# A grouped convolution in blocks of 16 positions, with one stationary operand for both batches

## The chip, the cores and the metric

The kernel runs on one NeuronCore of a Trainium2 chip. The metric is the device time of one execution in microseconds (us). The engines are TensorE (PE; its weight loads are listed apart as PEld), VectorE (DVE), ScalarE (ACT), GpSimd (POOL) and SyncE (SP), which issues the transfers.

## What is computed

The input x has 64 batches of 64 channels and 1024 positions. Two blocks are added to it one after the other:

```
x = x + L0_ffn(L0_cond(x, cond))     # a mixed 1x1 convolution, then a routed layer with low-rank experts
x = x + L1_ffn(L1_cond(x, cond, s))  # a grouped convolution, then a layer with softmax-weighted experts

L1_cond: out = conv_general_dilated(x, weight, window_strides=(1,), padding=[(4, 4)], feature_group_count=4)
         # 64 channels in 4 groups of 16, 9 taps
         out = out + (c @ c_weight.T)[:, :, None] + bias[None, :, None]
L1_ffn:  result = x @ W.T + b;  q = x @ Wq.T;  k = x @ Wk.T       # over the 1024 positions
         w = softmax(sum(q * k) / sqrt(32));  h = x @ A.T
         return result + sum over experts of w * (h @ Bm.T)
```

## The kernel before

The 4096 rows (batch, channel) are cut into 32 tiles of 128 rows, two batches each. The kernel has two phases. Phase A runs the first block over all tiles and spills its rows, since the routing needs counts over all rows. Phase B (PE: `phase_b`, line 1397) runs the rest tile by tile. Between them lies a changeover in which the last three tiles of phase A and tiles 0 to 2 of phase B are interleaved by hand.

Every fp32 product is done as three products of float32r parts: high x high, high x low, low x high (`split_product`, lines 1205 to 1207). In the convolution, the high and low weights lie side by side, so that one product of the high windows covers both and a second one adds the low windows.

Every engine has its own program and runs it in the order written; semaphores tie them. For tile t of phase B, TensorE runs, in this order: the first output products of tile t (`second`, k = 0 and 1: queries and keys), between them a transpose and the low-rank product of tile t+2 (`tw_turn`, `lora_first`); the first half of the convolution of tile t+1; half of output product k = 2; the second half of that convolution; the rest of k = 2, in it a transpose of the expert operand (line 1439); k = 3; and the expert product (line 1445).

VectorE runs for tile t: `tw_low(t+2)`, `x1_add(t+2)` (line 1044: the row of the next tile), `experts(t)` (lines 1149 to 1162), `conv_read_low(t+1)`, `hw_low(t)` (line 1169, the low part of the expert operand, for which TensorE waits), `gates(t+3)`, `z_low(t+2)`, `y_out(t)` (line 1177). ScalarE makes the high parts in the same order: `tw_high`, `q_copy`, `soft_exp`, `conv_high`, `hw_high`, `z_high`.

The convolution reads `z`: 16 channels of a group times 8 phases of position on the 128 partitions, and per batch and group a row of 129 positions i, each standing for 8 neighbouring positions. For a block of 8 output positions two windows are needed, i and i+1. So each of the 8 (batch, group) rows gives two stationary operands of 128 columns, `high[:, b, m:m + P]`, m = 0, 1, and the same two for the low parts. That makes 32 products and 32 weight loads a tile (lines 1346 and 1347): 16 with 256 columns and 16 with 128. The results of one batch (half h) fill two PSUM banks: banks 2 and 3 for h = 0, banks 0 and 1 for h = 1.

`z_high` (line 791) and `z_low` (line 1069) split `z` in two instructions each. `conv_read_low` reads a half in two instructions: line 1089 adds the bias to the one part, line 1092 adds the other part; both cover all 128 partitions and 512 elements. ScalarE rounds the result (`conv_high`, line 798), VectorE takes the rest (line 1096), and these two are the stationary operands of the output products.

In the changeover, TensorE starts phase B once line 1096 is done for tile 0. VectorE interleaves the read-out of tile 0 with the last evictions of phase A (line 910) and with the splits of the last weight chunks (`split_lo`, line 877). SyncE issues chunk N1+6 after a spill that waits for the last of these evictions. ScalarE splits that chunk (line 666) before `tw_high(2)` (line 777), which TensorE's low-rank product of tile 2 needs.

Of the kernel before, what the change touches and what calls it, by code (L numbers as in the profile page):

```python
# [25 lines left out]
P = 128  # L26
B, C, D = 64, 64, 1024
J = D // P
# [4 lines left out]
GRP, GC = 4, 16  # L33
# [14 lines left out]
OUT1 = 1664  # L48
# [8 lines left out]

S = J
W = P + 1
ZW = W + 1  # L60
BG = 2 * GRP

ALU = mybir.AluOpType
ACT = mybir.ActivationFunctionType
# [6 lines left out]
def program(nc, a, out):  # L71
    with ExitStack() as ctx:
        def sb(name, shape, dt=F32):
            return ctx.enter_context(nc.sbuf_tensor(name, shape, dt))
# [14 lines left out]
        def f32(ap):  # L89
            return ap.bitcast(F32)  # L90

        def positions(u, h):
# [4 lines left out]
        weights = sb("weights", [P, J * OUT1 * 2], F32R)  # L97
# [5 lines left out]
        part_h, part_l = part[:, 0, 0:BG * ZW], part[:, 1, 0:BG * ZW]  # L103
# [5 lines left out]
        zh = part_h.rearrange("p (b w) -> p b w", w=ZW)  # L109
        zl = part_l.rearrange("p (b w) -> p b w", w=ZW)  # L110
        Z0 = 3 * 2 * OUT1
        z0h, z0l = (weights[:, Z0 + s * BG * ZW:Z0 + (s + 1) * BG * ZW].rearrange("p (b w) -> p b w", w=ZW)
                    for s in range(2))
        whole = sb("whole", [P, J, P])
        z = sb("z", [P, BG, W])
        xo = sb("xo", [P, 2, D])
# [49 lines left out]
        hw = mixf[:, 320:448].rearrange("p (e r) -> p e r", e=E)  # L166
        hw_h = sb("hw_h", [P, P], F32R)
        hw_l = sb("hw_l", [P, P], F32R)

        ps = psum("ps", [P, 8, 512])  # L170
        BY0, BM0, BC = (4, 5, 7), (1, 2, 3), (0, 6)
# [135 lines left out]
        def at(t, n):  # L307

            return isinstance(t, int) and t == n
# [50 lines left out]
        def _(sp):  # L360
# [64 lines left out]
            def counts(*values):  # L425

                return [v if isinstance(v, int) else sp.snap(v) for v in values]
# [12 lines left out]
                    sp.dma_start(x1_round[u, h], src[:, q]).then_inc(x1_out[h], 16)  # L440

            def z_load(t, u):
                out_done, split_before = counts(t * 16 + 16, t * 2)
# [91 lines left out]
                load_row(t, u)  # L535

            def next_bias(t, u):
                read_before, = counts(t * 2 - 2)
# [114 lines left out]
        def _(act):  # L653
# [125 lines left out]
            def z_high(t):  # L779
                if at(t, 0):  # L780
                    act.wait_ge(main_done[1], TILES)
                if at(t, 1):
                    act.wait_ge(mix_done[2], TILES)
                high = z0h if at(t, 0) else zh
                for h in range(2):
                    if h == 0:
                        act.wait_ge(z_in, t * 32 + 32)
                        if later(t, 2):
                            act.wait_ge(conv_done, t * 2)
                    q = slice(GRP * h, GRP * h + GRP)  # L790
                    act.activation(high[:, q, 0:W], z[:, q, :], ACT.Copy).then_inc(z_hi, 1)

            def conv_high(t, u):
                for h in range(2):
                    act.wait_ge(conv_read, t * 2 + h + 1)
                    if h == 0 and later(t, 2):
                        act.wait_ge(y_done, t * 2 - 2)
                    act.activation(lhs_h[:, u, :, 64 * h:64 * h + 64], whole[:, :, 64 * h:64 * h + 64],  # L798
                                   ACT.Copy).then_inc(cv_hi, 1)

            def q_copy(t):
                act.wait_ge(q_done, t + 1)
# [56 lines left out]
        def _(dve):  # L859
# [202 lines left out]
                dve.tensor_tensor(tw_l, ps[:, tw_bank(t), 0:P], f32(tw_h), ALU.subtract).then_inc(tw_lo, 1)  # L1062

            def z_low(t):
                high, low = (z0h, z0l) if at(t, 0) else (zh, zl)
                for h in range(2):
                    dve.wait_ge(z_hi, t * 2 + h + 1)
                    q = slice(GRP * h, GRP * h + GRP)
                    dve.tensor_tensor(low[:, q, 0:W], z[:, q, :], f32(high[:, q, 0:W]), ALU.subtract).then_inc(z_lo, 1)

            def conv_read_low(t, u, it):

                if at(t, 0):
                    for k in range(2):
                        dve.wait_ge(x1_out[k], 16)
                    dve.wait_ge(xb_ready, 2)
                for h in range(2):
                    dve.wait_ge(conv_done, t * 2 + h + 1)
                    if h == 0:
                        dve.wait_ge(bias_ld[u], it * 16 + 16)  # L1080
# [4 lines left out]
                    parts = ps[:, pair0:pair0 + 2, :].rearrange("p k (g s n) -> p (k g) s n", g=2, s=2)  # L1085
                    part = [parts[:, :, s].rearrange("p g (r o) -> p g r o", r=J) for s in range(2)]
                    dst = whole[:, :, 64 * h:64 * h + 64].rearrange("p r (g o) -> p g r o", g=GRP)
                    add = bias_in[:, u, 64 * h:64 * h + 64].rearrange("p (g o) -> p g o", g=GRP)
                    dve.tensor_tensor(dst, part[0], add[:, :, None, :].to_broadcast([P, GRP, J, GC]),  # L1089
                                      ALU.add).then_inc(conv_part, 1)  # L1090
                    dve.wait_ge(conv_part, t * 2 + h + 1)
                    dve.tensor_tensor(dst, part[1], dst, ALU.add).then_inc(conv_read, 1)  # L1092
                for h in range(2):
                    dve.wait_ge(cv_hi, t * 2 + h + 1)
                    q = slice(64 * h, 64 * h + 64)
                    dve.tensor_tensor(lhs_l[:, u, :, q], whole[:, :, q], f32(lhs_h[:, u, :, q]),
                                      ALU.subtract).then_inc(cv_lo, 1)

            y_low(T3, 0)
# [102 lines left out]
        def _(pe):  # L1202
# [121 lines left out]
            def lora_first(t):  # L1324
                pe.wait_ge(tw_hi, t + 1)
                pe.wait_ge(tw_lo, t + 1)
                if later(t, 1):
                    if at(t, 1):
                        pe.wait_ge(x1_ready, 2)
                    else:  # L1330
                        pe.wait_ge(conv_read, t * 2 - 2)
                for h in range(2):
                    q = slice(512 * h, 512 * h + 512)
                    split_product(ps[:, BP0[h], :], (tw_h, tw_l), (lb0_h[:, q], lb0_l[:, q])).then_inc(lora0, 1)

            def conv(t, h):
                high, low = (z0h, z0l) if at(t, 0) else (zh, zl)
                pe.wait_ge(z_lo, t * 2 + 1 + h)
# [12 lines left out]
            def second(t, u, k, j0, j1, done=None):  # L1351
# [108 lines left out]
def laid_out(v):  # L1460
# [29 lines left out]
    a["w1"] = np.concatenate(cols1, axis=1).reshape(P, J, OUT1)  # L1490
# [5 lines left out]
    for s in range(S):  # L1496
        for m in range(2):
            for r in range(J):
                tap = s + J * m - r
                if 0 <= tap < TAPS:  # L1500
                    band[:, s, m, :, r, :] = w[:, :, :, tap].transpose(2, 0, 1)
# [16 lines left out]
```

## Time and profile before

| | before |
|---|---|
| median of 3 runs | 1289.77 us (1289.06 to 1290.28) |
| the profiled execution | 1290.04 us |
| its span, first to last instruction | 1288.3 us |
| TensorE busy | 1279.4 us, 99% |
| VectorE busy | 714.7 us, 55% |
| ScalarE busy | 280.4 us, 22% |
| GpSimd busy | 239.1 us, 19% |

The profile is of one execution. A busy share is a mean over stages. Products on TensorE are pipelined, and the ends shown are modelled: the distance between two starts tells what a product costs, not its duration. Phase A takes about the first 470 us, the changeover lies at about 470 to 530 us, and the rest is phase B, tile after tile.

### The profile page before, as it was taken

What the parts mean: (1) busy time and instruction counts of PE and PEld (TensorE: products, weight loads), DVE (VectorE), ACT (ScalarE), POOL (GpSimd) and SP (SyncE); (2) the same over time, 40 slices, a digit from 0 to 9 for tenths busy, and PEclk for the clock granted to TensorE, in tenths of its full rate; (3) what the DMA queues carried; (4) which work ended last, traced back from release to release, by engine and by line L of the source; (5) the groups of instructions that cost most, each with busy time, mean ns of one, the idle gap of its engine ahead of it and who ended that gap; (6) DMA issues with size and microseconds to landing.
All of it is one profiled execution on the core that took longest, in us unless ns stands there. A gap on an engine that the chain in (4) does not pass through costs nothing.

```text
span 1288.3 us, 20752 instructions
## 1 busy us (share of the span) xinstructions
PE 1279.4 (99%) x7223; PEld 1193.6 (93%) x7223; DVE 714.7 (55%) x1727; ACT 280.4 (22%) x515; POOL 239.1 (19%) x173
## 2 busy tenths in 40 slices
PE   9999999999999999999999999999999999999998
PEld 8999999999999998989889889988988988988997
DVE  6887877767777776634434444444443444344432
ACT  6323322222322234211111111111111111111110
POOL 2344522232322330001001001001100100100100
PEclk9999999999999999999999999999999999999999
DMA  8245433333333357434223323322422322342310
GB/s 292 91 133 182 147 114 109 120 128 114 118 109 112 104 195 236 121 88 119 72 71 115 91 69 104 104 69 88 119 70 84 113 80 69 106 102 70 91 47 33
DMA packets 83735, 141.55 MB, mean 110 GB/s; under 512 B 6641, under 2 KB 52081, under 8 KB 83697
## 3 DMA queue, kind: packets, MB, share of 16 engines
q1 hardware_dynamic: 83696, 141.06, 36.1%
q8 instruction: 22, 0.36, 0.1%
q14 instruction: 17, 0.13, 0.0%
HBM read 88.59 MB, written 52.45 MB: 109 GB/s over the span
## 4 chain that ended last, share of the span: by engine, by line
PE 92%; DVE 4%; DMA 1%; issue 1%; POOL 0%; ACT 0%; SPq 0%; DVEq 0%; POOLq 0%; ACTq 0%
PE ps L1205 28%; PE ps L1207 27%; PE ps L1206 27%; PE ps L1346 6%; PE ps L1347 2%; DMA staging<-in_w 1%; DMA z<-in_cpack 0%; DVE weights L877 0%; DVE row L910 0%; POOL mixw L581 0%; DVE part L902 0%; DVE mix_hl L887 0%; PE ps L1439 0%; DVE mixs L884 0%; PE ps L1322 0%
## 5 line engine op out<-in xcount | busy, mean ns | idle before, releaser
L1205 PE MATMUL ps<-weights,lhs_h 128*128 128x512 f32 (+2 forms) x1408 | 498.4, 354 | 0.8 <-issue 0.8
L1207 PE MATMUL ps<-weights,lhs_l 128*128 128x512 f32 (+2 forms) x1408 | 490.2, 348 | 0.0
L1206 PE MATMUL ps<-weights,lhs_h 128*128 128x512 f32 (+2 forms) x1408 | 489.1, 347 | 0.0
L1205 PEld LDWEIGHTS ps<-weights,lhs_h 128*128 128x128 f32 x1408 | 264.8, 188 | 23.9 <-issue 1.1
L1207 PEld LDWEIGHTS ps<-weights,lhs_l 128*128 128x128 f32 x1408 | 264.3, 188 | 20.8
L1206 PEld LDWEIGHTS ps<-weights,lhs_h 128*128 128x128 f32 x1408 | 264.7, 188 | 20.1
L645 POOL TENSOR_TENSOR xo<-row,wsum 128x512 f32<-128x512 f32 x60 | 76.8, 1306 | 662.4 <-DMA out_x<-xo 662.4
L1205 PE MATMUL ps<-weights 128*128 128x396 f32 x384 | 133.0, 346 | 0.0
L1206 PE MATMUL ps<-weights 128*128 128x396 f32 x384 | 132.3, 344 | 0.0
L1207 PE MATMUL ps<-weights 128*128 128x396 f32 x384 | 132.2, 344 | 0.0
L1177 DVE TENSOR_TENSOR xo<-ps,xo 128x512 f32<-128x512 f32 x64 | 43.1, 691 | 148.3 <-PE ps L1207 148.2
L1346 PE MATMUL ps<-conv_hl,part 128*128 128x256 f32 x496 | 117.4, 327 | 0.0
L1347 PE MATMUL ps<-conv_hl,part 128*128 128x128 f32 x496 | 110.6, 223 | 0.0
L681 ACT ACTIVATE part<-ps 128x396 fp32r<-128x396 f32 x96 | 48.2, 502 | 244.7 <-PE ps L1207 244.5
L1347 PEld LDWEIGHTS ps<-conv_hl,part 128*128 128x128 f32 x496 | 94.7, 191 | 1.4
L1346 PEld LDWEIGHTS ps<-conv_hl,part 128*128 128x128 f32 x496 | 93.7, 189 | 1.2
L598 POOL TENSOR_TENSOR row<-row,biased 128x788 f32<-128x788 f32 x31 | 62.9, 2028 | 139.4 <-DMA row<-in_xr 117.1
L902 DVE TENSOR_TENSOR part<-ps,part 128x396 fp32r<-128x396 f32 x96 | 54.5, 567 | 51.2 <-ACT part L681 49.5
L1089 DVE TENSOR_TENSOR whole<-ps,bias_in 128x512 f32<-128x512 f32 x64 | 44.0, 688 | 69.9 <-PE ps L1347 69.9
L798 ACT ACTIVATE lhs_h<-whole 128x512 fp32r<-128x512 f32 x64 | 40.5, 633 | 173.1 <-DVE whole L1092 173.1
L1205 PEld LDWEIGHTS ps<-weights 128*128 128x128 f32 x384 | 73.0, 190 | 0.5 <-issue 0.3
L1207 PEld LDWEIGHTS ps<-weights 128*128 128x128 f32 x384 | 72.7, 189 | 0.0
(151 smaller groups left out, 1436.0 us busy)
## 6 DMA issues: line engine op xcount, KB each, us to landing
row<-spill SPq DMA_DIRECT2D x30, 576.0 KB, 4.3
xo<-in_xt SPq DMA_DIRECT2D x32, 512.0 KB, 3.8
z<-x_round SPq DMA_DIRECT2D x64, 256.0 KB, 5.3
out_x<-xo SPq DMA_DIRECT2D x31, 512.0 KB, 2.7
x_round<-row SPq DMA_DIRECT2D x60, 256.0 KB, 2.0
row<-in_xr SPq DMA_DIRECT2D x31, 394.0 KB, 3.2
spill<-row SPq DMA_DIRECT2D x31, 394.0 KB, 4.0
staging<-in_w SPq DMA_DIRECT2D x8, 832.0 KB, 6.6
```

Source lines behind the costliest of these rows:

```text
L598: pool.tensor_tensor(dst, dst, biased[:, BANK0:OUT0], ALU.add).then_inc(row_ready12, 1)
L645: pool.tensor_tensor(natural[:, PAD * (1 - h):PAD * (1 - h) + J // 2, :], src[:, q].rearrange("p (s i) -> p s i", i=P), b1bc[:, q].rearran ...
L681: act.activation(yh[:, slot, :], ps[:, BY0[slot], 0:BANK0], ACT.Copy).then_inc(y_hi[k], 1)
L798: act.activation(lhs_h[:, u, :, 64 * h:64 * h + 64], whole[:, :, 64 * h:64 * h + 64], ACT.Copy).then_inc(cv_hi, 1)
L902: dve.tensor_tensor(yl[:, slot, :], ps[:, BY0[slot], 0:BANK0], f32(yh[:, slot, :]), ALU.subtract).then_inc(y_lo[k], 1)
L1089: dve.tensor_tensor(dst, part[0], add[:, :, None, :].to_broadcast([P, GRP, J, GC]), ALU.add).then_inc(conv_part, 1)
L1177: dve.tensor_tensor(o, ps[:, BQ[2 + h], :], o, ALU.add).then_inc(y_read, 1)
L1205: pe.matmul(out_ap, lhs[0], rhs[0], start=first, stop=False, skip_group_check=True)
L1206: pe.matmul(out_ap, lhs[0], rhs[1], start=False, stop=False, skip_group_check=True)
L1207: return pe.matmul(out_ap, lhs[1], rhs[0], start=False, stop=last, skip_group_check=True)
L1346: pe.matmul(dst, high[:, b, m:m + P], both, start=(m == 0), stop=False, skip_group_check=True)
L1347: mm = pe.matmul(dst[:, 0:P], low[:, b, m:m + P], conv_hl[:, m, g, 0, :], start=False, stop=(m == 1), skip_group_check=True)
```

## The change

The convolution works on blocks of 16 output positions. For such a block three windows are needed, at every second position: w, w+2, w+4, ... for w = 0, 1, 2. A stationary operand has 64 such blocks of both batches. Window 1 serves both halves k of the block, window 0 only the first and window 2 only the second. Per group that is one high product of 512 columns and two of 256, and one low product of 256 columns (two runs of 128, with 128 between them in PSUM) and two of 128. A half h is now two groups of both batches.

The windows have to lie contiguous, so `z_high` writes six instructions of 256 elements from every second element of `z`, and `z_low` five of 256 and two of 128 (tile 0: four and four). The room is found in `part`, `mix_hl` and `ones`, which phase B does not use, and for tile 0 in `weights`, `hw_h`, `hw_l` and `mix_hl`. The results lie on the partitions by (batch, block) and the two halves of the block in the columns, so the read-out goes in pieces of 64 partitions: for each half h, four instructions of 64x256 for the first part and four for the second, which move partitions 64 b to 64 k. The counters of the semaphores are raised to match. On the host, the rows of `w1` are put in another order and the two bands of the convolution weights change places.

```diff
+        def window_sets(t, part_of):
+            places = first if isinstance(t, int) and t == 0 else ahead
...
+        def windows_of_z(g, w):
+            return z[:, :, :].rearrange("p (b g) w -> p g b w", b=2)[:, g, :, w:w + P - 1:2]
...
             def z_high(t):
...
-                    act.activation(high[:, q, 0:W], z[:, q, :], ACT.Copy).then_inc(z_hi, 1)
+                    for w in range(3):
+                        act.activation(high[h, w][1].rearrange("p (g b i) -> p g b i", g=2, b=2),
+                                       windows_of_z(slice(2 * h, 2 * h + 2), w), ACT.Copy).then_inc(z_hi, 2)
...
             def z_low(t):
...
-                    dve.tensor_tensor(low[:, q, 0:W], z[:, q, :], f32(high[:, q, 0:W]), ALU.subtract).then_inc(z_lo, 1)
+                    for w in range(3):
+                        dve.wait_ge(z_hi, t * 12 + h * 6 + w * 2 + 2)
+                        both, flat = low[h, w]
+                        if flat is not None:
...
+                            dve.tensor_tensor(whole_set[0], windows_of_z(slice(2 * h, 2 * h + 2), w), f32(whole_set[1]),
+                                              ALU.subtract).then_inc(z_lo, 2)
+                            continue
+                        for g in range(2):
...
+                            dve.tensor_tensor(columns(both[g]), windows_of_z(2 * h + g, w),
+                                              f32(columns(high[h, w][0][g])), ALU.subtract).then_inc(z_lo, 1)
...
             def conv_read_low(t, u, it):
...
-                    dve.tensor_tensor(dst, part[0], add[:, :, None, :].to_broadcast([P, GRP, J, GC]),
-                                      ALU.add).then_inc(conv_part, 1)
-                    dve.wait_ge(conv_part, t * 2 + h + 1)
-                    dve.tensor_tensor(dst, part[1], dst, ALU.add).then_inc(conv_read, 1)
+                    for b in range(2):
+                        for k in range(2):
+                            q, to = slice(64 * b, 64 * b + 64), slice(64 * k, 64 * k + 64)
+                            dve.tensor_tensor(where_to[to, b], parts[q, :, k, 0],
+                                              add[to, b, :, None, :].to_broadcast([64, 2, J, GC]),
+                                              ALU.add).then_inc(conv_part, 1)
+                    dve.wait_ge(conv_part, t * 8 + h * 4 + 4)
+                    for b in range(2):
+                        for k in range(2):
+                            q, to = slice(64 * b, 64 * b + 64), slice(64 * k, 64 * k + 64)
+                            dve.tensor_tensor(where_to[to, b], parts[q, :, k, 1], where_to[to, b],
+                                              ALU.add).then_inc(conv_read, 1)
...
             def conv(t, h):
...
-                for g in range(GRP):
-                    b = GRP * h + g
-                    dst = ps[:, (BP1, BP0)[h][g // 2], (g % 2) * 256:(g % 2) * 256 + 256]
-                    for m in range(2):
-                        both = conv_hl[:, m, g, :, :].rearrange("p s n -> p (s n)")
-                        pe.matmul(dst, high[:, b, m:m + P], both, start=(m == 0), stop=False, skip_group_check=True)
-                        mm = pe.matmul(dst[:, 0:P], low[:, b, m:m + P], conv_hl[:, m, g, 0, :], start=False,
-                                       stop=(m == 1), skip_group_check=True)
+                for g in range(2):
+                    dst = ps[:, (BP1, BP0)[h][g], :].rearrange("p (k s n) -> p k s n", k=2, s=2)
+                    both = conv_hl[:, :, 2 * h + g, :, :]
+                    for w, out_k, rows in ((1, slice(0, 2), slice(0, 2)), (0, slice(0, 1), slice(1, 2)),
+                                           (2, slice(1, 2), slice(0, 1))):
+                        pe.matmul(dst[:, out_k], high[h, w][0][g], both[:, rows], start=(w == 1), stop=False,
+                                  skip_group_check=True)
+                        mm = pe.matmul(dst[:, out_k, 0, :], low[h, w][0][g], both[:, rows, 0, :], start=False,
+                                       stop=(w == 2), skip_group_check=True)
                 mm.then_inc(conv_done, 1)
```

## Rows read from the trace of the kernel before

**Rows 1.** Page, parts 1 and 2: busy engines, TensorE's granted clock.

```profile
PE 1279.4 (99%) x7223; PEld 1193.6 (93%) x7223; DVE 714.7 (55%) x1727; ACT 280.4 (22%) x515; POOL 239.1 (19%) x173
...
PEclk9999999999999999999999999999999999999999
```

**Rows 2.** Timeline, PE, one late tile: start us, us, line, out<-in.

```profile
756.85 0.28 PE L1346 MATMUL ps<-conv_hl,part 128*128 128x256 f32 x1
756.97 0.22 PE L1347 MATMUL ps<-conv_hl,part 128*128 128x128 f32 x1
757.03 0.34 PE L1346 MATMUL ps<-conv_hl,part 128*128 128x256 f32 x1
...
758.65 0.45 PE L1205 MATMUL ps<-weights,lhs_h 128*128 128x512 f32 x1
...
781.55 0.28 PE L1346 MATMUL ps<-conv_hl,part 128*128 128x256 f32 x1
```

**Rows 3.** Timeline, PEld, same tile: a half of the convolution's loads.

```profile
761.58 0.19 PEld L1346 LDWEIGHTS ps<-conv_hl,part 128*128 128x128 f32 x1
...
763.19 0.19 PEld L1205 LDWEIGHTS ps<-weights,lhs_h 128*128 128x128 f32 x1
```

**Rows 4.** Timeline, PE, same tile: wide products, first and last of a run.

```profile
768.22 0.39 PE L1205 MATMUL ps<-weights,lhs_h 128*128 128x512 f32 x1
...
771.63 0.39 PE L1205 MATMUL ps<-lora_b,hw_h 128*128 128x512 f32 x1
...
778.03 0.31 PE L1205 MATMUL ps<-weights,lhs_h 128*128 128x320 f32 x1
```

**Rows 5.** DVE: timeline of small instructions; of line 890 also min/median/max ns.

```profile
757.12 0.43 DVE L1149 TENSOR_TENSOR staging<-ps,mixw 128x256 f32<-128x256 f32 x1 [2.89 <-PE ps L1207]
...
257.93 0.47 DVE L890 TENSOR_TENSOR mix_hl<-mixs,mix_hl 64x64 fp32r<-64x64 f32 x2
...
L890 DVE TENSOR_TENSOR mix_hl<-mixs,mix_hl x64: 216/220/224, 27.4 to 449.4; 64x64 fp32r<-64x64 f32 x64
```

**Rows 6.** Timeline, DVE, changeover: read-out of tile 0, splits.

```profile
494.49 0.68 DVE L1089 TENSOR_TENSOR whole<-ps,bias_in 128x512 f32<-128x512 f32 x1
...
497.13 1.48 DVE L1096 TENSOR_TENSOR lhs_l<-whole,lhs_h 128x512 fp32r<-128x512 f32 x2
...
513.59 1.89 DVE L877 TENSOR_TENSOR weights<-staging,weights 128x1664 fp32r<-128x1664 f32 x1
515.39 1.28 DVE L1044 TENSOR_TENSOR row<-ps,row 128x512 f32<-128x512 f32 x2
...
523.62 0.28 DVE L1169 TENSOR_TENSOR hw_l<-ps,hw_h 128x128 fp32r<-128x128 f32 x1
```

**Rows 7.** Timeline, DVE and ACT, late tile.

```profile
759.72 0.69 DVE L1089 TENSOR_TENSOR whole<-ps,bias_in 128x512 f32<-128x512 f32 x1
...
763.45 0.69 DVE L1089 TENSOR_TENSOR whole<-ps,bias_in 128x512 f32<-128x512 f32 x1 [2.31 <-PE ps L1347]
...
772.61 1.30 DVE L1177 TENSOR_TENSOR xo<-ps,xo 128x512 f32<-128x512 f32 x2 [4.73 <-PE ps L1207]
...
765.84 1.15 ACT L791 ACTIVATE part<-z 128x516 fp32r<-128x516 f32 x2
```

**Rows 8.** Timeline, PE, changeover.

```profile
498.82 0.38 PE L1205 MATMUL ps<-weights,lhs_h 128*128 128x320 f32 x1 [0.78 <-issue]
...
510.76 0.47 PE L1205 MATMUL ps<-lora_b,mix_hl 128*128 128x512 f32 x1 [1.32 <-ACT mix_hl L777]
...
515.87 0.31 PE L1205 MATMUL ps<-weights,lhs_h 128*128 128x320 f32 x1
...
524.70 0.39 PE L1205 MATMUL ps<-lora_b,hw_h 128*128 128x512 f32 x1
```

**Rows 9.** Timeline, SP and ACT, changeover: issue and use of a weight chunk.

```profile
501.89 3.29 SPq L364 DMA_DIRECT2D staging<-in_w x2
...
508.58 1.59 ACT L666 ACTIVATE weights<-staging 128x1664 fp32r<-128x1664 f32 x1 [2.98 <-DMA staging<-in_w]
```

More of the change, by code:

```diff
@@ L168, in program, with columns, of_groups @@
         hw_l = sb("hw_l", [P, P], F32R)
+        ahead = [part[:, n // 4, n % 4 * 256:n % 4 * 256 + 256] for n in range(8)] + \
+                [mix_hl[:, n, :, :].rearrange("p s n -> p (s n)") for n in (1, 2, 3)]
+        first = [weights[:, Z0 + n * 256:Z0 + n * 256 + 256] for n in range(10)]
+        split_ahead = [ones[:, :], part[:, 0, 1024:1024 + P]]
+        split_first = [hw_h[:, :], hw_l[:, :]], [weights[:, Z0 + 2560:Z0 + 2560 + P], mix_hl[:, 0, 0, :]]
+        def window_sets(t, part_of):
+            places = first if isinstance(t, int) and t == 0 else ahead
+            halves = split_first if isinstance(t, int) and t == 0 else [split_ahead]
+            sets = {}
+            for h in range(2):
+                for w in range(3):
+                    n = part_of * 6 + h * 3 + w
+                    if n < len(places):
+                        whole_set = places[n]
+                        sets[h, w] = [whole_set[:, 0:P], whole_set[:, P:2 * P]], whole_set
+                    else:
+                        sets[h, w] = halves[n - len(places)], None
+            return sets
+        def columns(flat):
+            return flat.rearrange("p (b i) -> p b i", b=2)
+        def windows_of_z(g, w):
+            return z[:, :, :].rearrange("p (b g) w -> p g b w", b=2)[:, g, :, w:w + P - 1:2]
+        def of_groups(tokens, h):
+            return tokens[:, :, :].rearrange("p j (b t) -> p j b t", b=2)[:, :, :, 32 * h:32 * h + 32]
         ps = psum("ps", [P, 8, 512])
@@ L537, in next_bias @@
             def next_bias(t, u):
-                read_before, = counts(t * 2 - 2)
+                read_before, = counts(t * 8 - 8)
                 sp.wait_ge(conv_read, read_before)
@@ L783, in z_high @@
                     act.wait_ge(mix_done[2], TILES)
-                high = z0h if at(t, 0) else zh
+                high = window_sets(t, 0)
                 for h in range(2):
@@ L1064, in z_low @@
             def z_low(t):
-                high, low = (z0h, z0l) if at(t, 0) else (zh, zl)
+                high, low = window_sets(t, 0), window_sets(t, 1)
                 for h in range(2):
-                    dve.wait_ge(z_hi, t * 2 + h + 1)
-                    q = slice(GRP * h, GRP * h + GRP)
-                    dve.tensor_tensor(low[:, q, 0:W], z[:, q, :], f32(high[:, q, 0:W]), ALU.subtract).then_inc(z_lo, 1)
+                    for w in range(3):
+                        dve.wait_ge(z_hi, t * 12 + h * 6 + w * 2 + 2)
+                        both, flat = low[h, w]
+                        if flat is not None:
+                            whole_set = [f.rearrange("p (g b i) -> p g b i", g=2, b=2) for f in (flat, high[h, w][1])]
+                            dve.tensor_tensor(whole_set[0], windows_of_z(slice(2 * h, 2 * h + 2), w), f32(whole_set[1]),
+                                              ALU.subtract).then_inc(z_lo, 2)
+                            continue
+                        for g in range(2):
+                            if at(t, 0) and g == 1 and w == 2:
+                                dve.wait_ge(lora0, 4)
+                            dve.tensor_tensor(columns(both[g]), windows_of_z(2 * h + g, w),
+                                              f32(columns(high[h, w][0][g])), ALU.subtract).then_inc(z_lo, 1)
             def conv_read_low(t, u, it):
@@ L1084, in conv_read_low @@
                     pair0 = (BP1, BP0)[h][0]
[L1085 to L1088, printed above, removed]
-                    dve.tensor_tensor(dst, part[0], add[:, :, None, :].to_broadcast([P, GRP, J, GC]),
-                                      ALU.add).then_inc(conv_part, 1)
@@ L1091, in conv_read_low @@
-                    dve.wait_ge(conv_part, t * 2 + h + 1)
-                    dve.tensor_tensor(dst, part[1], dst, ALU.add).then_inc(conv_read, 1)
+                    parts = ps[:, pair0:pair0 + 2, :].rearrange("p g (k s r o) -> p g k s r o", k=2, s=2, r=J)
+                    where_to = whole[:, :, :].rearrange("p r (b g o) -> p b g r o", b=2, g=GRP)[:, :, 2 * h:2 * h + 2]
+                    add = bias_in[:, u, :].rearrange("p (b g o) -> p b g o", b=2, g=GRP)[:, :, 2 * h:2 * h + 2]
+                    for b in range(2):
[4 more added lines that the diff above has]
+                                              ALU.add).then_inc(conv_part, 1)
@@ L1330, in lora_first @@
                     else:
-                        pe.wait_ge(conv_read, t * 2 - 2)
+                        pe.wait_ge(conv_read, t * 8 - 8)
                 for h in range(2):
@@ L1336, in conv @@
             def conv(t, h):
-                high, low = (z0h, z0l) if at(t, 0) else (zh, zl)
-                pe.wait_ge(z_lo, t * 2 + 1 + h)
+                high, low = window_sets(t, 0), window_sets(t, 1)
+                pe.wait_ge(z_lo, t * 12 + h * 6 + 6)
                 if h == 1 and before_end(t, 1):
                     pe.wait_ge(x1_ready, t * 2 + 4)
-                for g in range(GRP):
-                    b = GRP * h + g
-                    dst = ps[:, (BP1, BP0)[h][g // 2], (g % 2) * 256:(g % 2) * 256 + 256]
-                    for m in range(2):
-                        both = conv_hl[:, m, g, :, :].rearrange("p s n -> p (s n)")
-                        pe.matmul(dst, high[:, b, m:m + P], both, start=(m == 0), stop=False, skip_group_check=True)
-                        mm = pe.matmul(dst[:, 0:P], low[:, b, m:m + P], conv_hl[:, m, g, 0, :], start=False,
-                                       stop=(m == 1), skip_group_check=True)
+                for g in range(2):
[7 more added lines that the diff above has]
+                                       stop=(w == 2), skip_group_check=True)
                 mm.then_inc(conv_done, 1)
```

21 lines of the change are left out of this document (6 added, 15 removed).

## The prediction

> **What bounds the kernel now.** I read the page's first two parts: TensorE is busy 99% of the span, at the full granted clock in all 40 slices (the 2.4 GHz level) [rows 1]. So a microsecond taken from TensorE is a microsecond off the time, as long as nothing else arrives late. The next view is the timeline of TensorE in one late tile. Each half of the convolution is eight pairs of a 256-column product (high part) and a 128-column product (low part). Seven pairs, from the start at 757.03 to the next line's start at 758.65, take 1.62 us, 0.231 us a pair [rows 2]. The same convolution starts again at 781.55, so a tile takes 24.70 us [rows 2].
>
> What sets 0.231? The weight loads step evenly: 14 steps from 761.58 to 763.19 are 1.61 us, 0.115 us each, whether the product between them is wide or narrow [rows 3]. Wide products run at their width: 15 of 512 columns take 3.41 us (768.22 to 771.63), 0.227 each, and 24 of 320 take 3.52 us (778.03 to the 781.55 of the convolution), 0.147 each [rows 2, 4]. From these two, a product costs 0.013 us plus 0.00042 a column: 256 columns 0.120 us (756.85 to 756.97 agrees [rows 2]) and 128 columns 0.067. 256 + 128 would be 0.187 us a pair, so 0.044 of the 0.231 is the load that a 128-column product is too short to cover. The convolution is paced by its loads, and its columns are not its limit. That is the part that the change addresses.
>
> **What the change removes from TensorE.** Per half and group it now runs 512 high, 256 low, 256 high, 128 low, 256 high, 128 low: the same 1,536 columns, six loads instead of eight. By the rows: 0.227 + 3 x 0.120 + 2 x 0.111 (a 128-column product that waits for its successor's load, 0.231 - 0.120) = 0.81 us. Two groups are 1.62 us a half, against 8 x 0.231 = 1.85. The gain is 0.23 us a half, 0.46 a tile. If every narrow step costs a bare 0.115 instead, a half is 1.60 and the gain 0.25; if the 512-column product exposes the load behind it, 0.20. Tiles 0 and 1 are computed in the changeover between the two phases, where TensorE waits for others, and count nothing. Tiles 2 to 31 are 30 x 0.46 = **13.9 us** (12 to 15).
>
> No product of the kernel before writes or reads two separate runs; the low product of the middle window now does (2 x 128 columns, 128 apart, four a tile). I take no extra cost, because its 256 columns are still runs of 128 contiguous elements, and keep the price for a rival: at most 0.111 us each.
>
> **What it adds on VectorE.** The convolution's read-out goes from four instructions of 128x512 to sixteen of 64x256 a tile, since each must move partitions by 64. A 256-element instruction takes 0.43 us [rows 5] and one of 512 0.69, 0.0010 us an element; the 0.22 us of 64x64 on half of the partitions [rows 5] lies on the same line, so half the partitions save nothing. How closely they follow one another is not shown for this form. Independent instructions on all partitions overlap: two of 512 take 1.28 us where one takes 0.68, so the second starts 0.60 after the first, 0.08 before it ends [rows 6]. That gives 0.35 as the lower end. The nearest row is a pair in the first phase that works on the lower and then the upper 64 partitions with no wait between: two of 0.22 us take 0.47 [rows 5], so the second starts 0.25 after the first, behind its end. The read-out alternates in the same way, so I take 0.43 + 0.03 = 0.46 a piece. Sixteen then take 15 x 0.46 + 0.43 = 7.3 us against 2.7 now (494.49 to the end that overlaps the line at 497.13 [rows 6]): **+4.6 us a tile**, or +3.2 at the lower end.
>
> The Trainium skill ("VectorE: DVE Perf Modes", Two Vector instructions with no wait between them) states that an instruction that starts in another quadrant of partitions than the last one is held until the earlier ones have finished. The pair of [rows 5] agrees. By that rule the read-out costs the 4.6 more, without it 3.2.
>
> The low part of the windows goes from two instructions of 516 to five of 256 and two of 128, about 2.1 us against 1.21 (overlapping, at 0.35 and 0.21 a piece against 0.61): +0.87 us. The source is read with every second element; should that halve the rate, +2.5. ScalarE's high part goes from two of 1.15 us together [rows 7] to six, which I put at 1.8 to 2.4.
>
> **Where this is hidden: tiles 2 to 31.** In the late tile VectorE starts the read-out at 759.72 [rows 7] (L1089, L1092), and what waits for it on TensorE is the expert product (L1445), for which VectorE splits a transposed operand behind it (L1169); TensorE starts that product at 771.63 [rows 4], about 771.2 after the change. The second half of the convolution was taken up at 763.45 after 2.31 us of waiting for TensorE [rows 7]; now the first half's read-out lasts until 763.4, so this wait goes. 759.72 + 7.3 = 767.0, plus 1.4 for the split of the read-out (2.7 us after 494.49 comes 497.2, and the line at 497.13 ends at 498.61 [rows 6]), plus 0.28 for the operand = 768.7. So 2.4 us are left. They would be gone at 0.46 + 2.4/16 = 0.61 us an instruction. The z windows follow until about 771.2 and are wanted only in the next convolution, and what stands behind them on VectorE starts at 772.61 [rows 7]. TensorE never waits here; I cost the added work at nothing, and 0.1 us an instruction beyond 0.61 would cost 1.6 us in each of 30 tiles.
>
> SyncE waits on the renumbered counters with the z load and the bias load. By the order of its own queue it reaches each of them behind a store that waits for a later VectorE instruction than the one counted (the z load stands behind the store of a row that VectorE adds after these windows), so these waits cost nothing. On ScalarE the windows stand last in the tile, with nothing behind them but work that waits for TensorE.
>
> **Where it is not hidden: the changeover.** There VectorE's read-out of tile 0 stands between TensorE and its next work. TensorE starts the second phase at 498.82, 0.2 us after the split that begins at 497.13 and takes 1.48 [rows 6, 8]. This moves by 4.6. Further on TensorE waited 1.32 us at 510.76 for ScalarE [rows 8], which sat behind a weight chunk: its transfer is issued at 501.89, after an eviction that follows the read-out on VectorE, and lands at 508.58, 6.7 us later [rows 9]. If that transfer takes as long as before, 510.76 moves by 4.6 too; if it lands quicker with the queue emptier, TensorE's own 4.6 less the 1.32 of idle, 3.3, remains. I take 3.6.
>
> Then tile 1. VectorE's longer window split (+0.87) stands before the last two weight splits. The last one starts at 513.59 and takes 1.89, to 515.48, and TensorE wants it at 515.87 [rows 6, 8]; of the 0.87 some 0.63 comes through. The read-out of tile 1 adds 4.6 behind that. The operand split that ended at 523.90 [rows 6] ends 0.63 + 4.6 later, at 529.1, and TensorE, which started the expert product at 524.70 [rows 8], starts it at 529.3: 4.6 more. This tile has no room, because parts of its two output products were done before. The convolutions of tiles 0 and 1 end earlier, but VectorE decides there. The loss is 3.6 + 4.6 = **8.2 us** (7.9 to 9.2; with overlapping instructions 1.9 + 3.2 = 5.1; with half-rate windows up to 11).
>
> **The sum.** The profiled execution took 1290.04 us (span 1288.3, 1.7 around it), 0.27 above the median of 1289.77. 1290.04 - 13.9 + 8.2 = 1284.3, and against the median 1284.0.
>
> **The rivals.**
>
> First, the split instructions overlap after all. The price is 0.35 each, the loss 5.1, the time 1290.04 - 13.9 + 5.1 - 0.27 = 1281. For it speaks that they touch different halves and carry no wait; against it the pair of [rows 5].
>
> Second, on the other side: the two-run low product. If writing two separate runs breaks the stream, it costs as much as two 128-column products paced by loads, 0.23 instead of 0.12. Four a tile are 0.44 us, the gain is gone, and the changeover remains: 1297, 0.6% slower. It decides from 0.05 us a product on (13.9 - 8.2 over 120 products). For it: no row shows such a product. Against it: the runs are long, and nothing else in a product depends on where its columns go.
>
> The Trainium skill ("SBUF — State Buffer", the note on cachelines) says that any non-contiguous PSUM access pattern significantly slows matmuls; no row here shows one, and by that sentence this rival would come in.
>
> Third, the change doesn't do what it says: the pace is that of columns in this place (384 in 0.231 us), so fewer loads save nothing: 1298. The even steps of [rows 3], the same behind wide and narrow products, speak against it.
>
> Fourth, VectorE takes over the late tiles: at 0.75 us an instruction, 2.2 us a tile, 1351. The durations of [rows 5] leave no reason.
>
> **How the numbers follow.** The forecast has 0.60 (1282 to 1286.5), the overlap rival 0.15, a dearer changeover (half-rate windows, a slow transfer, 1286.5 to 1288.5) 0.10, the two-run product 0.09 (its small prices end between), unchanged pace 0.04, VectorE 0.02. Within 0.2% of 1289.77 is what a measurement of this kernel cannot tell from no change: 1287.2 to 1292.3. Faster: 0.60 + 0.15 + 0.06 = 0.81. Same: 0.04 + 0.04 = 0.08. Slower: 0.11. The range is 1280 to 1289: from the overlap case with the larger gain to the dearer changeover.
>
> **What would show it.** Right: a late tile of 24.2 us, a half of the convolution of 1.62 us with loads still 0.115 apart next to the narrow products; read-out instructions 0.46 apart; TensorE starting phase two some 4.6 us later and its expert product of tile 0 some 8 us later, and no wait of TensorE after that. Wrong: a middle low product that takes more than 0.17 us, a step of the loads other than 0.115, read-out steps of 0.35, or a TensorE wait in each late tile for the transposed operand.

## The result, and the profile after

| | before | after |
|---|---|---|
| median (20 runs each) | 1289.88 us (1288.24 to 1292.93) | 1288.36 us (1286.52 to 1289.21) |
| ratio, 95% interval | | 0.9986 [0.998, 0.9992] |
| the profiled execution | 1290.04 us | 1289.12 us |
| its span | 1288.3 us | 1287.3 us |

The change saves 0.14%, where 0.45% was forecast. The time lies inside the range, but most of the forecast gain of 5.8 us is missing: the time is 4.4 us above the forecast. It also lies in the band (1287.2 to 1292.3) that the prediction called no change and gave 0.08; the interval from 20 runs of each kernel lies below 1, though close to it.

The page of the kernel after, parts 1 and 2 (busy time of each engine, then tenths in 40 slices):

```profile
PE 1270.9 (99%) x6967; PEld 1178.4 (92%) x6967; DVE 877.3 (68%) x2272; ACT 306.5 (24%) x643; POOL 238.3 (19%) x173
...
PEclk9999999999999998899999999999999999999999
```

Against [rows 1], 256 products are gone and VectorE has 163 us more. New is the 8 in the 16th and 17th slice of TensorE's granted clock (slices of 32.2 us, so 483 to 547 us): the changeover.

The late tile first. Timeline of TensorE, kernel after, one half of the convolution and the product behind it (start, modelled duration, line, out<-in):

```profile
764.66 0.39 PE L1389 MATMUL ps<-conv_hl,part 128*128 128x512 f32 x1
764.89 0.28 PE L1391 MATMUL ps<-conv_hl,part 128*128 128x256 f32 x1
765.00 0.28 PE L1389 MATMUL ps<-conv_hl,part 128*128 128x256 f32 x1
765.12 0.22 PE L1391 MATMUL ps<-conv_hl,part 128*128 128x128 f32 x1
765.18 0.33 PE L1389 MATMUL ps<-conv_hl,part 128*128 128x256 f32 x1
765.35 0.22 PE L1391 MATMUL ps<-conv_hl,mix_hl 128*128 128x128 f32 x1
...
766.22 0.44 PE L1248 MATMUL ps<-weights,lhs_h 128*128 128x512 f32 x1
```

A half takes 1.56 us, where [rows 2] have 1.80 (756.85 to 758.65). The second row is the two-run low product: 0.11 us to its successor, no more than a contiguous one of 256 columns. The loads of the same half, in part (PEld):

```profile
764.89 0.19 PEld L1389 LDWEIGHTS ps<-conv_hl,part 128*128 128x128 f32 x1
765.01 0.19 PEld L1391 LDWEIGHTS ps<-conv_hl,part 128*128 128x128 f32 x1
765.12 0.19 PEld L1389 LDWEIGHTS ps<-conv_hl,part 128*128 128x128 f32 x1
765.23 0.19 PEld L1391 LDWEIGHTS ps<-conv_hl,mix_hl 128*128 128x128 f32 x1
```

Next to these products they step by 0.11 to 0.12 us, as in [rows 3]. VectorE in a late tile of the kernel after, from the second four of the read-out on:

```profile
745.01 1.78 DVE L1135 TENSOR_TENSOR whole<-ps,whole 64x256 f32<-64x256 f32 x4
746.83 1.78 DVE L1128 TENSOR_TENSOR whole<-ps,bias_in 64x256 f32<-64x256 f32 x4
748.64 1.78 DVE L1135 TENSOR_TENSOR whole<-ps,whole 64x256 f32<-64x256 f32 x4
750.46 1.36 DVE L1139 TENSOR_TENSOR lhs_l<-whole,lhs_h 128x512 fp32r<-128x512 f32 x2
751.84 0.29 DVE L1212 TENSOR_TENSOR hw_l<-ps,hw_h 128x128 fp32r<-128x128 f32 x1
```

Four read-out instructions step by 1.81 us, 0.45 each, and the operand split is done at 752.13. TensorE's expert product starts at 754.74, so 2.6 us are left and TensorE doesn't wait.

The two longest waits of TensorE, summed by what ended them (us in total, times, longest), kernel after:

```profile
PE ps L1248 <- ACT lhs_h L826: 5.7, 1, 5.7
PE ps L1248 <- DVE hw_l L1212: 4.2, 1, 4.2
```

Both lie in the changeover, and both happen once. TensorE's timeline there:

```profile
503.41 0.60 PE L1248 MATMUL ps<-weights,lhs_h 128*128 128x320 f32 x1 [5.66 <-ACT lhs_h L826]
503.81 0.47 PE L1249 MATMUL ps<-weights,lhs_h 128*128 128x320 f32 x1
504.08 0.47 PE L1250 MATMUL ps<-weights,lhs_l 128*128 128x320 f32 x1
...
515.84 0.40 PE L1248 MATMUL ps<-lora_b,mix_hl 128*128 128x512 f32 x1
...
533.65 0.77 PE L1248 MATMUL ps<-lora_b,hw_h 128*128 128x512 f32 x1 [4.24 <-DVE hw_l L1212]
534.21 0.63 PE L1249 MATMUL ps<-lora_b,hw_h 128*128 128x512 f32 x1
534.64 0.63 PE L1250 MATMUL ps<-lora_b,hw_l 128*128 128x512 f32 x1
...
541.26 0.40 PE L1248 MATMUL ps<-lora_b,mix_hl 128*128 128x512 f32 x1
...
546.17 0.39 PE L1389 MATMUL ps<-conv_hl,part 128*128 128x512 f32 x1
```

Against [rows 8], phase two starts 4.59 us later, the low-rank product of tile 2 5.08 later and the expert product of tile 0 8.95 later. The convolution of tile 2, from which on tile follows tile evenly, starts at 546.17. The kernel before:

```profile
534.61 0.28 PE L1346 MATMUL ps<-conv_hl,part 128*128 128x256 f32 x1
```

That is 11.6 us later. After each long wait the products are slow: 320 columns step by 0.27 instead of 0.147, 512 columns by 0.43 instead of 0.23. The windows show why (length, busy time and count of PE, PEld, DVE, ACT and POOL, then the granted clock, DMA share, GB/s), kernel after:

```profile
503.40:505.00 1.60, 1.59 (x6) 1.60 (x7) 1.60 (x2) 0.94 (x1) 0.00 (x0) 0.50 0.51 192
...
533.60:536.00 2.40, 2.35 (x6) 1.92 (x7) 2.40 (x9) 1.01 (x4) 0.00 (x0) 0.50 0.01 3
536.00:539.00 3.00, 3.00 (x12) 2.91 (x11) 1.08 (x2) 0.00 (x0) 0.00 (x0) 0.50 0.27 106
```

The granted clock is 0.50 behind both waits, the 1.2 GHz level; before, it was full in all of [rows 1]. The account of the profiled executions closes: 1290.04, less 30 tiles of 0.415 us (a mean of 24.642 us a tile before and 24.227 after, over 29 tiles), 12.45, plus 11.57 in the changeover, is 1289.16; measured 1289.12.

### The profile page after: what moved, and what is told of

Read it like the earlier page. It is cut to its first block, busy times and chain, and to the rows that moved or that the text cites. A ratio compares the mean times of both kernels' runs of the same rounds, so it can differ in the third digit from the quotient of the medians.

```text
span 1287.3 us, 21332 instructions
## 1 busy us (share of the span) xinstructions
PE 1270.9 (99%) x6967; PEld 1178.4 (92%) x6967; DVE 877.3 (68%) x2272; ACT 306.5 (24%) x643; POOL 238.3 (19%) x173
## 4 chain that ended last, share of the span: by engine, by line
PE 92%; DVE 5%; issue 1%; DMA 1%; POOL 0%; ACT 0%; SPq 0%; DVEq 0%; POOLq 0%; ACTq 0%
PE ps L1248 28%; PE ps L1250 28%; PE ps L1249 28%; PE ps L1389 5%; PE ps L1391 2%; DVE whole L1135 1%; DVE whole L1128 1%; DMA z<-in_cpack 0%; DVE row L937 0%; POOL mixw L608 0%; DVE part L929 0%; DVE mix_hl L914 0%; PE ps L1365 0%; PE ps L1483 0%; PE ps L1288 0%
## 5 line engine op out<-in xcount | busy, mean ns | idle before, releaser
L1135 DVE TENSOR_TENSOR whole<-ps,whole 64x256 f32<-64x256 f32 x256 | 107.9, 422 | 8.2
L1128 DVE TENSOR_TENSOR whole<-ps,bias_in 64x256 f32<-64x256 f32 x256 | 107.7, 421 | 7.0
L1389 PE MATMUL ps<-conv_hl,part 128*128 128x512 f32 x372 | 103.4, 344 | 0.0
L1192 DVE TENSOR_TENSOR staging<-ps,mixw 128x256 f32<-128x256 f32 x32 | 13.6, 425 | 97.0 <-PE ps L1250 96.8
L1071 DVE TENSOR_TENSOR row<-ps,row 128x512 f32<-128x512 f32 x60 | 41.4, 691 | 51.8 <-PE ps L1250 51.6
L1389 PEld LDWEIGHTS ps<-conv_hl,part 128*128 128x128 f32 x372 | 69.9, 188 | 6.6
L1248 PEld LDWEIGHTS ps<-weights 128*128 128x128 f32 x384 | 73.0, 190 | 0.5 <-issue 0.3
```

Of the source, the lines that this page charges most:

```text
L1071: dve.tensor_tensor(base[:, q], ps[:, BP0[h], :], base[:, q], ALU.add).then_inc(x1_ready, 1)
L1128: dve.tensor_tensor(where_to[to, b], parts[q, :, k, 0], add[to, b, :, None, :].to_broadcast([64, 2, J, GC]), ALU.add).then_inc(conv_part, 1)
L1135: dve.tensor_tensor(where_to[to, b], parts[q, :, k, 1], where_to[to, b], ALU.add).then_inc(conv_read, 1)
L1248: pe.matmul(out_ap, lhs[0], rhs[0], start=first, stop=False, skip_group_check=True)
L1389: pe.matmul(dst[:, out_k], high[h, w][0][g], both[:, rows], start=(w == 1), stop=False, skip_group_check=True)
```

## The experiments

Theory: the late tiles gain what the rows say; the changeover gives nearly all of it back, by VectorE's read-out of tiles 0 and 1 and by the slow clock behind the two waits that it makes. Rivals: the clock is harmless there, since TensorE waits again anyway; the loss comes from something else in the new tiles; the read-out's price is that of the 64-partition form and not of the partitions changing; the pace of columns, not loads; a read-out that is not hidden in late tiles.

**The two waits filled.** TensorE gets products of 512 columns into PSUM banks, 23 in the first wait and 16 in the second (warm_both), or only the 23 (warm_one); nobody reads their results.

```diff
+            def filler(bank, n):
+                for _ in range(n):
+                    pe.matmul(ps[:, bank, :], conv_hl[:, 0, 0, 0, :],
+                              conv_hl[:, 0, 0:2, :, :].rearrange("p g s n -> p (g s n)"),
+                              start=True, stop=True, skip_group_check=True)
...
+                if at(t, 0):
+                    pe.wait_ge(mix_read[2], TILES - 2)
+                    filler(6, 23)
...
+                if at(t, 0):
+                    filler(5, 16)
```

> The changed kernel with TensorE kept at work in its two long waits of the changeover: 23 products of 512 columns into an unused bank before the wait for the read-out of tile 0, and 16 before the wait for the expert operand of tile 0; their results are thrown away. Theory clock: in the changed kernel TensorE idles 5.7 and 4.2 us there, and its granted clock is 0.5 for some 5 us after each; the first costs about 2.0 us, the second about 2.6. With the fillers the waits on VectorE stay as long, but the clock stays at 1.0 and the time falls from 1288.4 by 4.6 to about 1283.8 (1283.3 to 1284.8). Rival, the waits alone: the lost time is all in VectorE's read-out, the clock costs nothing that is not hidden, and the time stays at 1288.4 or rises by what the fillers overrun.

> As the run before, with fillers only in the first wait. Theory clock: the first slow stretch goes, the second stays: about 1286.4, the low-rank product of tile 2 starts some 2 us earlier than 515.84, and the stretch after the expert product of tile 0 still shows the clock at 0.5. Rival, the waits alone: 1288.4.

Measured: both filled 1285.89 us, ratio to before 0.9964 [0.9951, 0.9978]; one filled 1287.99, 0.9981 [0.9972, 0.999]. Filling both saves 2.5 us against the kernel after, filling the first alone 0.4, which can't be told from nothing. Expected were 1283.8 and 1286.4, so both missed, by a price of 2.0 us for the first stretch. TensorE's timeline with both filled:

```profile
503.22 0.38 PE L1248 MATMUL ps<-weights,lhs_h 128*128 128x320 f32 x1 [0.32 <-issue]
...
514.83 0.47 PE L1248 MATMUL ps<-lora_b,mix_hl 128*128 128x512 f32 x1 [1.31 <-ACT mix_hl L804]
...
533.38 0.47 PE L1248 MATMUL ps<-lora_b,hw_h 128*128 128x512 f32 x1 [0.59 <-DVE hw_l L1212]
...
538.47 0.40 PE L1248 MATMUL ps<-lora_b,mix_hl 128*128 128x512 f32 x1
```

The granted clock is 1.0 throughout. From the expert product to the next low-rank product it is 5.09 us, in the kernel after 7.61: the second slow stretch cost 2.5 us, and that is the saving. The first one cost little, because at the full clock TensorE waits 1.31 us for ScalarE at 514.83 and VectorE sets the expert product in both kernels (533.38, 533.65). With the first wait alone filled it starts at 532.42, 1.2 us earlier; 0.4 of that lies ahead of the changeover, so a price of up to 0.8 us is not excluded. So the rival (the clock is harmless, TensorE waits again) is right, or nearly so, for the first wait and wrong for the second.

**The old convolution for the tiles of the changeover.** Tiles 0 and 1 (hybrid_two), or tile 0 alone (hybrid_one), take the 32 products and the read-out by 128 partitions of the kernel before, with windows written for the changed order of the rows; the others are as changed. hybrid_one has `t < 1` in place of `t < 2`.

```diff
+        def by_batch(t):
+            return isinstance(t, int) and t < 2
...
+                    if by_batch(t):
...
+                        dve.tensor_tensor(dst, halves[0], add[:, :, None, :].to_broadcast([P, GRP, J, GC]),
+                                          ALU.add).then_inc(conv_part, 4)
...
+                            pe.matmul(dst, stationary(t, 0, b, m), both, start=(m == 0), stop=False,
+                                      skip_group_check=True)
```

> Tiles 0 and 1 use the convolution of before (32 loads, read-out in four instructions on all 128 partitions, with the rows in the changed order), tiles 2 to 31 the changed one. Theory changeover: the whole loss is the read-out of tiles 0 and 1 and what follows from it. Then the changeover takes as long as before (phase two starts at about 498.8, the expert product of tile 0 at 524.7 to 525.3, the clock stays at 1.0), and the gain of 0.415 us in each of 30 tiles is left: 1289.9 - 12.4 = 1277.5 (1277 to 1278.5, as the windows of tile 1 take VectorE 0.7 us longer). Rival: the loss lies in another part of the change (transfers, the renumbered waits, the new windows): over 1282.

> Only tile 0 uses the convolution of before, tiles 1 to 31 the changed one. Theory changeover with clock: the first wait is gone, the second stays, at about 4 us, and with it the slow stretch of 2.6 us behind it: 1289.9 - 12.4 + 3.9 + 2.6 = 1284.0 (1283 to 1285). If the second wait is caused by the first one, it is gone as well: 1278. If it brings no slow clock without the first: 1281.4.

Measured: hybrid_two 1278.07 us, ratio 0.9903 [0.9888, 0.9918]; hybrid_one 1284.18, 0.9955 [0.9939, 0.997]. TensorE's timeline, hybrid_two:

```profile
499.45 0.38 PE L1333 MATMUL ps<-weights,lhs_h 128*128 128x320 f32 x1 [1.09 <-ACT lhs_h L867]
...
525.88 0.39 PE L1333 MATMUL ps<-lora_b,hw_h 128*128 128x512 f32 x1
```

With both tiles in the old form phase two and the expert product start near [rows 8], and the clock stays full: the loss of the change sits in these two tiles. What is left is the gain of the late tiles: 1290.33 (before, on that chip) less 12.45 is 1277.9. With only tile 0 in the old form the second wait stays, and the slow clock with it (TensorE's timeline, hybrid_one):

```profile
529.78 0.74 PE L1333 MATMUL ps<-lora_b,hw_h 128*128 128x512 f32 x1 [4.26 <-DVE hw_l L1297]
530.32 0.63 PE L1334 MATMUL ps<-lora_b,hw_h 128*128 128x512 f32 x1
...
536.45 0.39 PE L1333 MATMUL ps<-lora_b,mix_hl 128*128 128x512 f32 x1
```

So that wait is made by the read-out of tile 1 and needs no wait ahead of it. The slow stretch behind it was cheaper here: from the expert product to the next low-rank product it is 6.67 us, 1.6 more than with both waits filled, where the trace of the kernel after has 2.5 more. no_move (6.65) and extra_4 (6.67), described below, are like hybrid_one. The price thus differs between executions, and what decides it is not shown: of the 20 runs of the kernel after, 11 have a mean granted clock of 0.994, as the profiled one, and 9 have 0.996, as the trace of extra_4. That hybrid_one's time agrees with the 1284.0 expected, which has 2.6 for this stretch, is in part luck. hybrid_two is the best version here, faster than both.

**What the read-out costs: partitions that change.**

```diff
-    q, to = slice(64 * b, 64 * b + 64), slice(64 * k, 64 * k + 64)
+    q, to, c = slice(64 * b, 64 * b + 64), slice(64 * b, 64 * b + 64), (b + k) % 2
```

> The changed kernel, but each read-out instruction writes the same 64 partitions that it reads, so the batches land in the wrong place: the move by 64 partitions is left out, the output is not the reference's. The sixteen 64x256 instructions of a tile now go lower, lower, upper, upper instead of lower, upper, lower, upper. If an instruction is held only when its partitions change, steps alternate between about 0.35 and 0.46 us, four take about 1.58 instead of 1.78 us, sixteen 0.8 less, and in the changeover both tiles give some of it back: 1286.5 to 1287.5. If the 64-partition form costs 0.45 whatever it follows, four still take 1.78 us and the time is that of the changed kernel, 1288.4. The late tiles are the same in both.

Measured: 1286.8 us, ratio 0.9972 [0.9961, 0.9984]. VectorE's timeline, late tile (the second row has four instructions):

```profile
745.76 1.55 DVE L1135 TENSOR_TENSOR whole<-ps,whole 64x256 f32<-64x256 f32 x4
747.34 1.36 DVE L1139 TENSOR_TENSOR lhs_l<-whole,lhs_h 128x512 fp32r<-128x512 f32 x2
```

Four now step by 1.58 us (745.76 to 747.34), as the theory of the partitions said, and not by 1.81; in the trace single ones step by 0.34 where the partitions stay and by 0.44 where they change. PSUM is read as in the kernel after, in the same order; what changed are the partitions of the operands in SBUF, the one written among them. The waits of TensorE shrink to 4.7 and 3.3 us, 0.9 less each (expected 0.8). The 1.6 us saved may be in part the cheaper stretch behind the second wait, so the price of the move is read from the steps and not from the time.

**The room in late tiles.** Two, and then five, read-out instructions more for each half of tiles 2 to 31 (extra_4, extra_10; in the second the two 2 of the first lines are 5).

```diff
+                    for n in range(2 if later(t, 2) else 0):
+                        i = 2 * h + n
+                        q, to = slice(64 * (i // 2 % 2), 64 * (i // 2 % 2) + 64), slice(64 * (i % 2), 64 * (i % 2) + 64)
+                        dve.tensor_tensor(spare[to, i // 2 % 4], parts[q, :, i % 2, 0],
+                                          add[to, 0, :, None, :].to_broadcast([64, 2, J, GC]), ALU.add)
```

> The changed kernel with two more 64x256 instructions in front of each half's read-out in tiles 2 to 31 (four a tile, 1.8 us of VectorE), whose results nobody reads. The theory says that the added read-out work is hidden there with 2.4 to 2.6 us left before TensorE's expert product: no TensorE wait in a late tile, 1288.4 (1287.5 to 1290). Rival, no cover: 30 x 1.8 = 54 us more, 1342.

> As the kernel with four more, but ten more a tile in tiles 2 to 31 (4.5 us of VectorE; their results are read by nobody). With 2.4 to 2.6 us of room the expert product waits 1.9 to 2.1 us in each of 30 tiles: 1345 to 1352, if TensorE's granted clock stays at its upper level; a wait of that length every tile may also cost clock, which would come on top. If VectorE had much more room than worked out, no change: 1288.

Measured: four more 1288.88 us, ratio 0.9989 [0.9979, 0.9998], the same as the kernel after; ten more 1345.42 (one run). VectorE's timeline with ten more, the first half's read-out in a late tile:

```profile
783.91 2.16 DVE L1129 TENSOR_TENSOR biased<-ps,bias_in 64x256 f32<-64x256 f32 x5
786.00 1.77 DVE L1134 TENSOR_TENSOR whole<-ps,bias_in 64x256 f32<-64x256 f32 x4
```

and TensorE's, the expert product of the same tile:

```profile
797.24 0.47 PE L1254 MATMUL ps<-lora_b,hw_h 128*128 128x512 f32 x1 [1.68 <-DVE hw_l L1218]
```

Five take 2.09 us, ten 4.2, and TensorE waits 1.68: 2.5 us were hidden. The tile is 1.90 us longer (26.18 against 24.28 in the loop), a little more than the wait. The granted clock stays full all the while (windows):

```profile
560.00:900.00 340.00, 318.40 (x1742) 278.80 (x1742) 255.58 (x663) 57.13 (x156) 33.23 (x26) 1.00 0.29 85
```

**The pace of loads.**

```diff
-                        mm = pe.matmul(dst[:, out_k, 0, :], low[h, w][0][g], both[:, rows, 0, :], start=False,
+                        for n in range(2 if w == 1 else 1):
+                            k, r = (n, n) if w == 1 else (out_k, rows)
+                            mm = pe.matmul(dst[:, k, 0, :], low[h, w][0][g], both[:, r, 0, :], start=False,
```

> The changed kernel with the middle window's low product cut into two of 128 columns on the same stationary operand, in all tiles: the same columns and the same sums, 28 weight loads a tile instead of 24. If loads set the pace of narrow products, each of the four costs 0.11 us more: 0.44 a tile, 13 us over 30 tiles, 1301.5, about the kernel before plus the changeover. If the columns set it, nothing: 1288.4. If a second load of the same operand is cheaper, in between.

Measured: 1299.29 us, ratio 1.0068 [1.0051, 1.0085], 10.9 us above the kernel after. TensorE's timeline, late tile, begin and end of the half:

```profile
767.45 0.39 PE L1389 MATMUL ps<-conv_hl,part 128*128 128x512 f32 x1
767.68 0.33 PE L1393 MATMUL ps<-conv_hl,part 128*128 128x128 f32 x2
767.85 0.33 PE L1389 MATMUL ps<-conv_hl,part 128*128 128x256 f32 x1
...
769.22 0.45 PE L1248 MATMUL ps<-weights,lhs_h 128*128 128x512 f32 x1
```

The same columns with 28 loads: 1.77 us a half instead of 1.56, 0.105 for each load added. Loads set the pace here; the columns don't.

## Why the forecast missed

By its own steps:

- **The convolution's gain: held, and given back in small part.** Foreseen 1.62 us a half and 0.46 us a tile. A half measures 1.56 and was 1.79 to 1.80, so the convolution gains 0.46. Both halves were put 0.05 to 0.06 too long (1.85 for the old one, as the first of its pairs takes 0.18 and not 0.231: 756.85 to 757.03 in [rows 2]); that this falls out of the difference is luck. But a tile gets only 0.415 shorter, 12.45 us in all for 13.9. The term should have been checked against the wide products behind the convolution. In one late tile of each kernel, nine of them behind the second half take 2.14 us after and 2.11 before. low_split has the same read-out and needs 2.09, so that VectorE slows them is not shown; why 0.04 us a tile goes is open.
- **The two-run product: free.** It takes 0.11 us to its successor, as one of 256 contiguous columns does, and that rival falls. The Trainium skill ("SBUF — State Buffer", the note on cachelines) warns that a PSUM access pattern that isn't contiguous slows matmuls significantly. The measurement differs for runs of 128 columns with 128 between them, and it decides.
- **The read-out, 0.46 us a piece: held, and with it the hold by partitions.** 0.45 measured. The rule of the Trainium skill ("VectorE: DVE Perf Modes", Two Vector instructions with no wait between them) agrees with no_move: there every second instruction keeps the partitions of the one ahead of it, and four take 0.23 us less. The overlap rival falls.
- **Late tiles cost nothing: held.** 2.4 us of room were worked out, the timeline has 2.6, and the ten extra instructions find 2.5.
- **The windows' split:** seven instructions take 2.2 us, for 2.1 foreseen. The source's step of two elements costs nothing that shows. That the windows have to lie contiguous at all is not shown: no run takes a stationary operand with a step in it.
- **The changeover: this is the step that failed.** "The loss is 3.6 + 4.6 = 8.2 us". The sum ends where the expert product of tile 0 starts, as if TensorE then ran on as before. It ran on at the 1.2 GHz level and lost 2.6 us more, 11.57 in all. The sum had moved TensorE's starts, and had no term for what 5.7 and 4.2 us without work do to its granted clock. The waits themselves were in the sum; before, the ones there are 0.78 and 1.32 us [rows 8], with the granted clock full behind them. The trace of before has one slow stretch from which a price could have been read: at the very start of the program, products of 396 columns step by 0.33 us (8.15 to 8.48) and later by 0.18 (14.56 to 14.74). The view gives a granted clock of 1.00 there too, so what makes them slow is not shown.

Up to the expert product the loss is 8.95, 0.75 more than the sum, and that is its first term. VectorE's timeline, the kernel before:

```profile
510.37 0.29 DVE L1062 TENSOR_TENSOR mix_hl<-ps,mix_hl 128x128 fp32r<-128x128 f32 x1 [4.53 <-ACT mix_hl L777]
...
519.59 0.68 DVE L1089 TENSOR_TENSOR whole<-ps,bias_in 128x512 f32<-128x512 f32 x1
```

and the kernel after:

```profile
514.74 0.29 DVE L1089 TENSOR_TENSOR mix_hl<-ps,mix_hl 128x128 fp32r<-128x128 f32 x1 [5.79 <-ACT mix_hl L804]
...
524.59 1.77 DVE L1128 TENSOR_TENSOR whole<-ps,bias_in 64x256 f32<-64x256 f32 x4
...
533.22 0.29 DVE L1212 TENSOR_TENSOR hw_l<-ps,hw_h 128x128 fp32r<-128x128 f32 x1
```

On this path, which decides the start of the expert product, the first term is 4.37 us (510.37 to 514.74), for 3.6 taken between bounds of 3.3 and 4.6. The weight chunk is issued 5.48 us later (501.89 in [rows 9], 507.37 after), more than the read-out's 4.6, because the eviction ahead of it now waits 0.78 us for TensorE; ScalarE takes the chunk up 5.6 us after its issue, where [rows 9] have 6.7. Tile 1 is as worked out: 0.63 more up to its read-out (9.85 for 9.22) and 4.60 for the read-out (8.63 to the operand split, for 4.03 from 519.59 to 523.62 [rows 6]).

The missing 4.4 us are then 1.45 from the tile and 3.4 from the changeover (2.6 of it the clock, 0.75 the first term), less 0.5, because the profiled execution of after lies 0.76 above its median where 0.27 was taken. That puts it among the times of the rival "a dearer changeover", but by another cause than the two named there: the windows ran at the full rate, and the weight chunk's transfer was not slower.

The Trainium skill ("TensorE: Matmul & The Clock Gate", Part 1) states that a clock gate lets the array run at the lower of two rates when it has been idle. The rows agree: 0.50 behind the two waits, and full with both filled. That page was not weighed in the prediction, and by it the changeover would have been the place to look.

## What to carry to other kernels

A tile that is cheaper on the engine that bounds the steady state can be dearer where the pipeline is not yet full: cost the first tiles by themselves, and let them keep the old form if that is the shorter chain (here 1288.4 to 1278.1 us). Where a change makes TensorE wait for several microseconds in one place, look at the granted clock behind the wait, and at whether another engine will set the next start anyway; only where none does, the slow stretch is paid.

## What the runs showed that was not expected

- The granted clock was 0.50 behind single waits of 3.3 to 5.7 us. It stayed full with a wait of 1.64 to 1.71 us in each of 30 tiles.
- Not each slow stretch is paid in full: the first one here cost 0.4 us by the medians, which is within the noise, the second 2.5 us, and 1.6 in the traces of other runs.
- The order of the partitions in SBUF is enough to hold an instruction: no_move reads PSUM in the same order as the kernel after, and saves 0.23 us in four instructions.
